# Local attention layers: a tile's slot in a new order, with outputs turned one slot later, values in pair halves, and keys and V in other PSUM banks

## The edit

PE's slot runs the scores of tile t first, then the turn of the previous tile's outputs (it stood at the end of the previous slot), the query projection, and the output projection of tile t - 1. The attention-weighted values (`outputs`) are split by head pairs, 0 to 3 and 4 to 7, instead of by row half, so that matmuls on rows 0 to 63 and 64 to 127 alternate. Keys are turned into banks C instead of S, values go to D instead of C, and the value projection is last in the slot. ACT copies the outputs of tile t - 1 at the start of its slot, ahead of `roots` and `exps`. DVE does the query products between the maxima and the residual, and the sums behind them. Slot 5 has an interleaving of its own. GpSimd's `with_bias` moves behind the scaling.

```diff
@@ -1080,7 +1080,7 @@
 
         def queries(it, t, par):
             j = t % TT
-            tile(pe, "vc", it, t - 1)
+            tile(pe, "kc", it, t - 2)
             if j == 0:
                 wait(pe, "hid", it + (t // TT - 2))
                 wait(pe, "xs", it + t // TT)
@@ -1092,7 +1092,6 @@
         def keys(it, t, par):
             j = t % TT
             tile(pe, "pr", it, t - 2)
-            tile(pe, "kc", it, t - 2)
             for k in range(2):
                 last = pe.matmul(bank(S_AT + k), XS[:, 128 * j:128 * j + 128], WQKV[par][:, INNER + 512 * k:INNER + 512 * k + 512],
                                  start=True, stop=True)
@@ -1100,11 +1099,9 @@
 
         def vals(it, t, par):
             j = t % TT
-            tile(pe, "sq", it, t, 1)
-            tile(pe, "rq", it, t)
             for m in range(2):
                 for r in range(2):
-                    last = pe.matmul(bank(C_AT + m)[64 * r:64 * r + 64, :], XS[:, 128 * j + 64 * m:128 * j + 64 * m + 64],
+                    last = pe.matmul(bank(D_AT + m)[64 * r:64 * r + 64, :], XS[:, 128 * j + 64 * m:128 * j + 64 * m + 64],
                                      WQKV[par][:, 2 * INNER + 512 * r:2 * INNER + 512 * r + 512], start=True, stop=True)
             last.then_inc(done("v"), 1)
 
@@ -1118,19 +1115,22 @@
 
         def turn_keys(it, t):
             tile(pe, "nr", it, t)
+            tile(pe, "sq", it, t + 1, 1)
+            tile(pe, "rq", it, t + 1)
+            for p in range(PAIRS):
+                last = pe.transpose(bank(C_AT + p // 4)[:, 128 * (p % 4):128 * (p % 4) + 128],
+                                    ROT[t % 2][:, 1, 128 * p:128 * p + 128], ident)
+            last.then_inc(done("kt"), 1)
+
+        def scores(it, t):
+            j = t % TT
             tile(pe, "sq", it, t + 1)
             tile(pe, "rk", it, t + 1)
-            for p in range(PAIRS):
-                last = pe.transpose(bank(S_AT + p // 4)[:, 128 * (p % 4):128 * (p % 4) + 128],
-                                    ROT[t % 2][:, 1, 128 * p:128 * p + 128], ident)
-            last.then_inc(done("kt"), 1)
-
-        def scores(it, t):
-            j = t % TT
+            for r in range(2):
+                pe.matmul(bank(S_AT + r), identb, MASKB[:, min(j, 1), :], start=True, stop=True)
             tile(pe, "qc", it, t)
             tile(pe, "kc", it, t)
-            for r in range(2):
-                pe.matmul(bank(S_AT + r), identb, MASKB[:, min(j, 1), :], start=True, stop=True)
+            alone(pe)
             for p in range(PAIRS):
                 for r in range(2):
                     rows = slice(64 * r, 64 * r + 64)
@@ -1142,6 +1142,7 @@
 
         def turn_probabilities(it, t):
             tile(pe, "ex", it, t)
+            tile(pe, "vc", it, t + 1)
             if t % TT == 2:
                 wait(pe, "xo", it - 1)
             for p in range(PAIRS):
@@ -1156,13 +1157,14 @@
                 tile(pe, "res", it, t - 1)
                 pe.wait_ge(s_vb[t % 2], it * (TT // 2 * NVB) + (t // 2 + 2) * NVB)
                 alone(pe)
-            rows = slice(64 * half, 64 * half + 64)
-            for p in range(PAIRS):
-                for w in range(4):
-                    g = 4 * j + w
-                    v = VA[rows, g // 2 + 1, 64 * p:64 * p + 64] if g % 2 else VB[rows, g // 2, 64 * p:64 * p + 64]
-                    last = pe.matmul(bank(O_AT + half)[32 * w:32 * w + 32, 64 * p:64 * p + 64], PT[rows, p, 32 * w:32 * w + 32], v,
-                                     start=True, stop=True)
+            for p in range(4 * half, 4 * half + 4):
+                for r in range(2):
+                    rows = slice(64 * r, 64 * r + 64)
+                    for w in range(4):
+                        g = 4 * j + w
+                        v = VA[rows, g // 2 + 1, 64 * p:64 * p + 64] if g % 2 else VB[rows, g // 2, 64 * p:64 * p + 64]
+                        last = pe.matmul(bank(O_AT + r)[32 * w:32 * w + 32, 64 * p:64 * p + 64], PT[rows, p, 32 * w:32 * w + 32], v,
+                                         start=True, stop=True)
             if half:
                 last.then_inc(done("o"), 1)
 
@@ -1180,7 +1182,7 @@
             last.then_inc(done("wo"), 1)
 
         def turn_normal(it):
-            tile(pe, "qc", it, 5)
+            tile(pe, "vc", it, 6)
             for j in range(TT):
                 wait(pe, "xn0", it, j + 1)
                 last = pe.transpose(XNT[:, 128 * j:128 * j + 128], XN0[:, j, :], ident)
@@ -1191,7 +1193,8 @@
             if i == 0:
                 tile(pe, "ptc", it, 5)
             elif i == 1:
-                tile(pe, "vc", it, 7)
+                tile(pe, "sq", it, 7, 1)
+                tile(pe, "rq", it, 7)
             else:
                 wait(pe, "hid", it, 2)
             pe.matmul(GATE[i][0:m, :], W1[par][:, DI + at:DI + at + m], XN1[:], start=True, stop=True).then_inc(done("w1"), 1)
@@ -1206,30 +1209,40 @@
             last.then_inc(done("w2"), 1)
 
         def slot(it, t, par, ahead, feed=True):
+            out = t != 4 or feed
             scores(it, t)
-            if t != 4 or feed:
+            if out:
+                turn_outputs(it, t - 1)
+            if feed and t == 5:
+                turn_normal(it)
+            queries(it, t + 2, ahead)
+            if out:
                 project_out(it, t - 1, ahead if t == 5 else par)
-            queries(it, t + 2, ahead)
             if feed and t == 5:
                 wait(pe, "xn1", it)
             turn_probabilities(it, t)
             keys(it, t + 2, ahead)
-            outputs(it, t, 0)
-            vals(it, t + 2, ahead)
-            outputs(it, t, 1)
             if feed and t == 5:
                 widen(it, par, 0)
+            outputs(it, t, 0)
+            if feed and t == 5:
                 widen(it, par, 1)
                 wait(pe, "hid", it, 1)
             turn_queries(it, t + 1)
             if feed and t == 5:
+                outputs(it, t, 1)
                 widen(it, par, 2)
-            turn_keys(it, t + 1)
-            turn_outputs(it, t)
-            if feed and t == 4:
-                turn_normal(it)
+                tile(pe, "qc", it, t + 1)
+                vals(it, t + 2, ahead)
+                wait(pe, "hid", it)
+                turn_keys(it, t + 1)
+            else:
+                turn_keys(it, t + 1)
+                outputs(it, t, 1)
+                tile(pe, "qc", it, t + 1)
+                vals(it, t + 2, ahead)
             if t == 5:
-                tile(pe, "qc", it, 6)
+                tile(pe, "vc", it, 7)
                 transpose_x(it + 2)
                 if feed:
                     narrow(it, par)
@@ -1245,11 +1258,14 @@
         pe.wait_ge(s_w[0], 16 * NW)
         transpose_x(0)
         for t in range(2):
+            tile(pe, "sq", 0, t - 1)
+            tile(pe, "rq", 0, t - 1)
             queries(0, t, 0)
-            tile(pe, "sq", 0, t - 1)
             tile(pe, "rk", 0, t - 1)
             keys(0, t, 0)
+            tile(pe, "vc", 0, t - 1)
             vals(0, t, 0)
+        tile(pe, "vc", 0, 1)
         turn_queries(0, 0)
         turn_keys(0, 0)
         for t in (4, 5):
@@ -1280,7 +1296,7 @@
             j = t % TT
             tile(act, "v", it, t)
             act.activation(VA[:, 2 * j + 1:2 * j + 3, :].rearrange("p m c -> p (m c)"),
-                           two(C_AT).rearrange("p m c -> p (m c)"), ACT.Copy).then_inc(done("vc"), 1)
+                           two(D_AT).rearrange("p m c -> p (m c)"), ACT.Copy).then_inc(done("vc"), 1)
 
         def copy_queries(it, t):
             tile(act, "qt", it, t)
@@ -1291,7 +1307,7 @@
             j = t % TT
             tile(act, "kt", it, t)
             act.activation(KT[:, :, WIN + 128 * j:WIN + 128 * j + 128],
-                           two(S_AT).rearrange("p a (h n) -> p (a h) n", n=128), ACT.Copy).then_inc(done("kc"), 1)
+                           two(C_AT).rearrange("p a (h n) -> p (a h) n", n=128), ACT.Copy).then_inc(done("kc"), 1)
 
         def exps(it, t):
             tile(act, "pr", it, t)
@@ -1323,6 +1339,8 @@
             act.activation(GE[i % 2][0:m, :], GATE[i][0:m, :], ACT.Gelu, bias=SM[par][0:m, 3 + i:4 + i]).then_inc(done("ge"), 1)
 
         def slot(it, t, par, feed=True):
+            if t != 4 or feed:
+                copy_outputs(it, t - 1)
             roots(it, t + 1)
             exps(it, t)
             if t == 5 and feed:
@@ -1330,15 +1348,17 @@
             squares(it, t + 2, 0)
             copy_probabilities(it, t)
             squares(it, t + 2, 1)
-            copy_values(it, t + 2)
             if t == 5 and feed:
                 gelus(it, par, 0)
                 gelus(it, par, 1)
-            copy_queries(it, t + 1)
-            if t == 5 and feed:
+                copy_queries(it, t + 1)
                 gelus(it, par, 2)
-            copy_keys(it, t + 1)
-            copy_outputs(it, t)
+                copy_values(it, t + 2)
+                copy_keys(it, t + 1)
```

(47 more changed lines are left out.)

## What the kernel has to compute

```python
for i in range(6):
    x = attn_layer(shift_tokens(x), Wqkv[i], q_scale[i], k_scale[i], Wo[i]) + x
    x = ffn_layer(shift_tokens(x), ln_g[i], ln_b[i], W1[i], b1[i], W2[i], b2[i]) + x

def attn_layer(x, Wqkv, qs, ksc, Wo):            # 16 heads of 64
    q, k, v = split(x @ Wqkv)
    q, k = rotary(l2norm(q) * qs), rotary(l2norm(k) * ksc)
    # windows of 32 queries, each sees its own and the previous 32 keys
    attn = softmax(where(mask, -big, 8 * q @ k.T))
    return (attn @ v) @ Wo

def ffn_layer(x, g, bln, W1, b1, W2, b2):
    a, gate = split((layernorm(x) * g + bln) @ W1 + b1)
    return a * gelu(gate) @ W2 + b2
```

## The kernel as it stood

| what | value |
|---|---|
| median of 3 runs | 5764.88 us (5764.53 to 5770.38) |
| profiled execution's own time, its span | 5762.94 us, 5761.1 us |
| busy over the span: PE, DVE, ACT, POOL | 88%, 71%, 57%, 33% |
| stretch 1930 to 5700 us (the local layers) | 3770.00 us, PE busy 3470.20, DVE 2906.74, ACT 2372.14, POOL 1796.37 |
| stretch 3000 to 3800 us | 800.00 us, PE busy 742.69, DVE 620.02, ACT 506.17, POOL 387.35 |
| granted TensorE clock in both stretches | 0.99 of full speed |
| waits in 3000 to 3800 us | DVE L1406 for PE L1138: 46.8 us; PE L1133 for ACT L1293: 13.0 us; PE L1148 for ACT L1299: 8.7 us |

### One profiled run, no edit

How to read it: one execution, slowest core, us unless ns; L and a number is a source line. 1 busy time by engine, 2 the same in 40 slices (tenths; PEclk the granted TensorE clock), 3 DMA queues, 4 the chain that set the end, 5 groups by cost and what they waited for, 6 DMA issues and landing times. The chain is left out here.

```text
span 5761.1 us, 180908 instructions
## 1 busy us (share of the span) xinstructions
PE 5085.2 (88%) x73094; PEld 3139.4 (54%) x73288; DVE 4085.1 (71%) x8121; ACT 3259.5 (57%) x4469; POOL 1909.0 (33%) x1113
## 2 busy tenths in 40 slices
PE   6888898888888789999999999999999999999996
PEld 2344444444444356666666666666666666666664
DVE  4566565565655577777777777777777777777776
ACT  3444464444644456666666666666666566666664
POOL 0000000000000054544445444444445444454443
PEclk9989898898988899999999999999999999999998
DMA  2000000000000021112111211112111211121113
GB/s 96 3 7 5 3 5 3 7 5 3 5 3 7 28 68 43 43 46 66 43 44 43 66 42 45 42 44 65 44 43 45 62 43 46 44 62 44 46 43 82
DMA packets 222878, 213.60 MB, mean 37 GB/s; under 512 B 78027, under 2 KB 190942, under 8 KB 220494
## 3 DMA queue, kind: packets, MB, share of 16 engines
q1 hardware_dynamic: 222030, 201.62, 13.8%
HBM read 67.20 MB, written 18.94 MB: 15 GB/s over the span
## 5 line engine op out<-in xcount | busy, mean ns | idle before, releaser
L1542 POOL TENSOR_TENSOR l_ROT<-l_ROT,l_T 128x1024 f32<-128x1024 f32 x392 | 929.4, 2378 | 720.9 <-DVE l_T L1388 709.3
L1548 POOL TENSOR_TENSOR l_ROT<-l_ROT,l_RN 128x1024 f32<-128x1024 f32 x390 | 733.6, 1902 | 844.1 <-ACT l_RN L1315 844.1
L503 ACT ACTIVATE b_PR<-b_SPO,b_NB 128x128 f32<-128x128 f32 (+3 forms) x1024 | 554.9, 559 | 291.1 <-DVE b_NB L625 265.1
L625 DVE CUSTOM_DVE_ANT_0 b_SPO<-banks,b_BIAS 128x128 f32<-128x128 f32 (+3 forms) x1024 | 488.5, 486 | 226.3 <-PE banks L354 139.8
L1266 ACT ACT_TABLE_LOAD x437 | 560.7, 1283 | 11.6 <-issue 3.6
L1164 PEld LDWEIGHTS banks<-l_VB,l_PT 64*32 64x32 f32 x12416 | 363.5, 107 | 332.8 <-issue 332.6
L1382 DVE TENSOR_TENSOR l_ROT<-banks,l_ROPE 128x1024 f32<-128x1024 f32 x392 | 478.9, 1222 | 81.6 <-ACT l_SQ L1276 72.4
L1388 DVE TENSOR_TENSOR l_T<-banks,l_ROPE 128x512 f32<-128x512 f32 x784 | 500.6, 679 | 0.0
L1276 ACT ACTIVATE l_SQ<-banks 128x1024 f32<-128x1024 f32 x392 | 401.0, 1023 | 156.4 <-PE banks L1097 100.3
L365 PE MATMUL banks<-w_ident,b_PR 128*128 128x128 f32 x2560 | 447.2, 291 | 37.2 <-ACT b_PR L503 37.2
L365 PEld LDWEIGHTS banks<-w_ident,b_PR 128*128 128x128 f32 x2560 | 274.0, 141 | 363.8 <-DVE b_PT L225 114.9
(11 more groups left out here) (195 smaller groups left out, 9873.2 us busy)
## 6 DMA issues: line engine op xcount, KB each, us to landing
l_VB<-l_VA SPq DMA_DIRECT2D x784, 128.0 KB, 2.3
l_XA<-scratch_x_work SPq DMA_DIRECT2D x51, 256.0 KB, 2.9
l_XR<-scratch_x_work SPq DMA_DIRECT2D x49, 256.0 KB, 3.4
scratch_x_work<-l_XO SPq DMA_DIRECT2D x48, 256.0 KB, 3.2
l_WQKV<-in_Wqkv SPq DMA_DIRECT2D x7, 1536.0 KB
l_XL<-l_XRES SPq DMA_DIRECT2D x193, 32.0 KB
l_XL<-l_XRES SPq DMA_DIRECT2D x193, 31.8 KB
b_PT<-scratch_ebrow SPq DMA_DIRECT2D x4, 1024.0 KB, 9.5
```

The costliest lines, as they stand in the source:

```text
L503: act.activation(PR[u % NS][:, 0:n], SP_[u % NS][:, 0:n], ACT.Exp, bias=NBI[u % NS][:], scale=-1.0)\
L625: ve.tensor_tensor_reduce(out=SP_[u % NS][:, 0:n], in0=SC[u % NS][:, 0:n], in1=bias, scale=-1.0, scalar=3e38, op0=ALU.add, op1=ALU.min, ac ...
L1542: pool.tensor_tensor(x, x, T2[:, i, :], ALU.add).then_inc(done("ad"), 1)
L1548: pool.tensor_tensor(x, x, RN[:, LH * i:LH * i + LH].unsqueeze(2).broadcast_to([128, LH, LD]), ALU.mult).then_inc(done("nr"), 1)
```

## Timing with the edit

Run time went up by 8.2%.

The changed kernel takes 6237.3 us (median of 4 runs, 6227.85 to 6241.29), the kernel before 5764.7 us in the same comparison (4 runs). The ratio is 1.082 (95% interval 1.0799 to 1.0842): 8.2% slower, about 473 us. The direction was forecast, the size was not: 6237 us lies above the range of 5850 to 6160 us.

A forecast was written before the change was run, and what follows sets the result against it. It took TensorE as the limit before, and after it a slot loop lengthened by ScalarE's late copy and roots: 6 us a batch, about 290 us over 49 batches, giving 6050 us, range 5850 to 6160 us.

The forecast's parts named there:

- TensorE was the limit: In the local layers before the change, TensorE was taken as the limit, busy 742.69 of 800.00 us, VectorE close behind.
- 0.6 us a slot to gain from alternating row halves: In TensorE's outputs, alternation should save about 0.6 us a slot, 120 us in all if TensorE stayed the limit.
- the exponential would slip: On ScalarE, copy and roots would follow the late turn, with probabilities about 6.3 us after the scores' end, not 3.7.
- VectorE's idle time ahead of the products: VectorE would sit idle from 2.6 us after the scores' end until the query squares at 7.3 us.
- the next scores would end near 17.8 us: TensorE's next scores would end at 17.3 us, with handoffs 17.8 us, against 15.65 us for the shortest slot before.
- The walk: Hand count of one slot through ScalarE, VectorE and TensorE, from one scores' end to the next: 17.8 against 15.65 us.
- waits would absorb part of it: Waits that exist already would absorb some of the slots' changes, leaving 6 us a batch.
- slots 4 and 5 would lose 1.5 and 2 us: By the same walk slot 4 changes by about 1.5 us and slot 5 by about 2 us.
- The term of slot 4: In the layer norm's slot, the walk put the lengthening at about 1.5 us.
- 15.65 us was the slot to compare with: The shortest slot before, 15.65 us, was the base against which the walk's 17.8 us was set.
- The batch of 77.4 us: Four slots before the change were taken as 77.4 us from exponential to exponential, with about 49 such batches.
- The strongest way to the other side: Roots stay hidden and VectorE's last products set the cycle: about 5640 us; faster by over 0.2% had chance 0.14.

## Review

### Why the prediction had the direction right and the size wrong

**The main cause.** The change put two things onto one loop that limits a slot. The first is ScalarE's copy of the previous outputs: it needs a turn that now stands behind the scores, and it stands ahead of the root with its two table loads, so 1.0 + 3.0 us of ScalarE's work, once hidden beside the scores and the maxima, lies between the turn and the exponential. The second is VectorE's order, where the rotary products of the queries come before residual and sums: TensorE's outputs wait for the residual (86.6 us), and the layer norm's statistics for rows shifted by DMA behind it (89.0 us). TensorE's busy time didn't grow (3461 us against 3470 us in the local layers), its idle time did, from 300 to 789 us. With the roots alone put back ahead of the copy the changed kernel fell from 1.082 to 1.025 of the time before, with VectorE's order alone put back to 1.028, with both to 0.9955 (0.9939 to 0.9971). No more is needed to explain the loss. What the new banks and slot 5's interleaving do one by one was not measured; with both orders put back they have no net cost that shows.

**That TensorE was the limit and had 0.6 us a slot to gain from alternating row halves: right in kind.** The outputs went from 2.20 to 1.7 us a tile. The gain is off the critical path for the most part: the pair halves alone in the kernel before brought 0.39% (22 to 23 us) of some 95 us saved in busy time. As much was left of the change with both orders put back (0.45%).

**That the exponential would slip from about 2.6 us to 5.2 us behind the scores' end: right.** In a slot 2 of the changed kernel the scores ended at about 3361.1 and the exponential started at 3366.24. VectorE's idle time ahead of the products was put at 4.7 us; the trace has 4.51 us. The two table loads with the root took 3.04 us, forecast at 3.2. The Trainium skill, "ScalarE: Activation LUTs", section "What ACT_TABLE_LOAD costs", gives a load 1283 ns and adds about 1.38 us of drain for each switch. The trace agrees on the load (1283 ns, 437 times) and not on the drain: from the first load's start to the exponential's, two loads, two warming instructions and the root fill 3.04 us.

**That the next scores would end near 17.8 us: right.** The walk from one scores' end to the next, over VectorE's product ahead of the residual and TensorE's outputs behind it, gave 17.8 us for the plain slots; slots 2 and 3 measured 18.05 and 17.79 us.

**That waits would absorb part of it, and that slots 4 and 5 would lose 1.5 and 2 us: these steps failed.** The walk gave 2.15 us for each of the slots 2 and 3, about 1.5 for slot 4 and 2 for slot 5, together 7.8 us a batch. The prediction then took 6 us, for waits "that exist already", with no row behind the 1.8 us taken off. Measured were 2.13, 1.24, 3.33 and 3.05, together 9.8 us. So only slot 3 absorbed something, 0.9 us, while slots 4 and 5 lost 2.9 us more than the walk gave. Over 48 batches that is 138 us too little for slots 4 and 5 and 86 us too little by the deduction, against 44 us too much for slot 3: together 180 of the 187 us by which the forecast of 6050 us was low. Neither slip alone explains the miss: with 7.8 us a batch the forecast would have been 6147 us, still 90 us short.

**The term of slot 4 was mis-sized most, 1.5 us for 3.33.** The late residual was walked only to where it holds up TensorE's outputs. It also starts the DMA that shifts rows for the layer norm: VectorE's statistics waited for it 89.0 us over 48 batches, 1.85 us each. Behind them in VectorE's list stand the products of the keys, and TensorE's mask ahead of the next scores waited 111.1 us for those, 2.3 us each. With residual and sums put back in front, the first wait was gone, the second was 21.1 us, and slot 4 fell from 21.78 to 18.32 us. The slot with the feed-forward lost 1 us more than put. With the roots put back it gave 2.5 of its 3.05 us back, with residual and sums put back 1.36 us, with both all of it (24.54 us against 25.01 before). Which of its waits the walk missed wasn't taken apart.

**That 15.65 us was the slot to compare with: right for slot 2, wrong for slot 3.** It is the shortest slot. The mean of slot 2 before was 15.92 us, that of slot 3 16.55 us, and this is why slot 3 lost only 1.24 us where the walk gave 2.15. The batch of 77.4 us, read off once, has a mean of 75.92 us; only the count of batches, 49 for 48, hung on it.

**The strongest way to the other side** (VectorE sets the cycle, roots stay hidden, about 5640 us) did not occur as the change was written. With both orders put back the roots are hidden again, and the kernel took 5722.75 us: faster than before, by far less than forecast for this case.

**Single parts don't add up.** In the kernel before, the late turn with the early copy cost 7.35% alone, and the products-first order 9.37% alone, against 8.2% for the whole change. In the kernel before, turned keys and scores share banks, so that the mask waits for the key copy (122.5 us with the late turn alone, 58.7 us before), and the outputs take 0.5 us more. The changed kernel is rid of both, though its mask waits 111.1 us for VectorE instead. That these savings are why the whole costs less than its parts is argued from the waits; the new banks were never run alone.

### What to carry to other kernels

When an operation moves in one engine's list, ask what stands behind it in the lists of the engines that wait for it: a 1 us copy that must wait drags everything queued behind it, here two table loads, onto the path. Keep a switch of tables ahead of an instruction that can wait long: that swap alone took the changed kernel from 1.082 to 1.025. If a hand walk of the loop closes with a number, take something off for waits seen before only slot by slot, from rows: here one slot of four had such a cushion. And follow each result that is delayed to all of its readers, those behind a DMA too, and to what stands behind those readers in their engine's list.

### What the runs showed of the hardware that was not expected

**TensorE's granted clock fell in the midst of busy work, and idle time alone doesn't say when.** With VectorE's products first in the kernel before, PE once stood idle for 1.36 us in front of the outputs, did those at a granted clock of 1.00, and then had a granted clock of 0.55 over the value projection: near the lower level of 1.2 GHz, against 2.4 GHz. The projection took 3.36 us instead of 1.94 us. That idle time alone doesn't decide it: two slots on (3331.65 to 3333.01) PE had the same 1.36 us of idle time in front of the outputs, and the projection behind them had a clock of 1.00 and took 1.94 us. Over that kernel the projection's group of matmuls has 451.8 us against 381.1 us before, and the mean granted clock of the local layers is 0.95 against 0.99. The changed kernel has more idle time still (789 us of its local layers, against 633 us there and 300 us before), and a clock of 0.98. What sets the difference wasn't found.

**Alternating row halves gained a fifth, not a half.** A half of the outputs, 64 matmuls of 64x64, took 1.10 us on one row half and 0.87 us with the halves alternating. The Trainium skill, "TensorE: Matmul & The Clock Gate", in its part "Packing small matmuls — row/col tiling", says that matmuls on different tiles of the array run at the same time. The trace agrees that the alternation helps, by a fifth; it is far from a half.
